# Row-maximum score tiles of two attention heads, placed side by side in the two row halves of TensorE's array

**Profiler page.** The page is one execution under the profiler, slowest core; times in us unless marked ns, Lnnn a source line. Parts: engine busy times, 40 slices in busy tenths (PEclk is TensorE's granted clock), DMA queues, the critical chain, the costliest instruction groups (busy, mean ns, idle before and its releaser), DMA issues.

```text
span 250.6 us, 8450 instructions; the slowest of 8 cores (246.1 to 250.6 us)
## 1 busy us (share of the span) xinstructions
PE 231.8 (93%) x3049; PEld 169.6 (68%) x3049; DVE 179.5 (72%) x317; ACT 151.2 (60%) x230; POOL 170.1 (68%) x136
## 2 busy tenths in 40 slices
PE   6389979899999999999999999999998699899995
PEld 6244426566666665675676557788998578889995
DVE  2758785858988878978888789765669379673333
ACT  0639766547666676765856756667553276577672
POOL 5646596969949687496784978895326146776562
PEclk9959999999999999999999999999999799999999
DMA  5823548704603803620610430000000000000000
GB/s 143 229 85 77 138 100 174 249 8 106 172 0 70 208 5 100 161 98 5 162 30 4 112 80 3 0 5 0 3 4 3 1 4 3 0 4 25 3 0 24
DMA packets 9975, 16.26 MB, mean 65 GB/s; under 512 B 1864, under 2 KB 5456, under 8 KB 9936
## 3 DMA queue, kind: packets, MB, share of 16 engines
q1 hardware_dynamic: 8960, 15.08, 23.2%
q10 hardware_dynamic: 976, 0.65, 1.2%
HBM read 7.06 MB, written 0.26 MB: 29 GB/s over the span
## 4 chain that ended last, share of the span: by engine, by line
PE 72%; DVE 10%; issue 6%; DMA 4%; ACT 3%; SPq 2%; POOL 2%; DVEq 1%; ACTq 0%; POOLq 0%
PE psum L524 10%; PE psum L520 9%; PE psum L484 9%; PE psum L561 5%; PE psum L559 5%; PE psum L563 5%; PE psum L730 2%; DMA xb<-x 2%; PE psum L732 2%; PE psum L731 2%; PE psum L711 2%; PE psum L708 2%; PE psum L707 2%; PE psum L449 2%; PE psum L452 2%
## 5 line engine op out<-in xcount | busy, mean ns | idle before, releaser
L1002 POOL TENSOR_TENSOR probs_lo<-probs 128x1024 f16<-128x1024 f32 x48 | 97.0, 2028 | 40.4 <-ACT probs L869 40.1
L1094 DVE TENSOR_REDUCE mcol<-psum 128x1 f32<-128x1024 f32 x64 | 77.1, 1219 | 14.9 <-PE psum L484 14.3
L869 ACT ACTIVATE probs<-psum 128x1024 f32<-128x1024 f32 x64 | 65.5, 1024 | 29.6 <-PE psum L520 27.1
L559 PE MATMUL psum<-v_ext,probs 128*128 128x65 f16 x512 | 54.2, 193 | 0.9 <-issue 0.9
L561 PE MATMUL psum<-v_ext,probs 128*128 128x64 f16 x512 | 54.1, 195 | 0.0
L563 PE MATMUL psum<-v_ext,probs_lo 128*128 128x65 f16 x512 | 54.0, 192 | 0.0
L559 PEld LDWEIGHTS psum<-v_ext,probs 128*128 128x128 bf16 x512 | 48.0, 97 | 6.8 <-issue 1.3
L561 PEld LDWEIGHTS psum<-v_ext,probs 128*128 128x128 bf16 x512 | 47.9, 98 | 5.4
L563 PEld LDWEIGHTS psum<-v_ext,probs_lo 128*128 128x128 f16 x512 | 47.8, 99 | 0.0
L1017 POOL TENSOR_TENSOR h_lo<-h 128x256 f16<-128x256 f32 x48 | 29.5, 626 | 15.8 <-ACT h L903 15.0
L524 PE MATMUL psum<-q_both,k_stack 128*128 128x512 f16 (+1 forms) x160 | 38.1, 336 | 0.8 <-DVE mcol L1094 0.7
(11 more groups left out here) (116 smaller groups left out, 435.8 us busy)
## 6 DMA issues: line engine op xcount, KB each, us to landing
stage<-late SPq DMA_DIRECT2D x9, 512.0 KB, 5.7
k_stack<-k_nat SPq DMA_DIRECT2D x28, 128.0 KB, 2.4
k_one<-k_nat SPq DMA_DIRECT2D x14, 128.0 KB, 2.6
q_both<-q_nat SPq DMA_DIRECT2D x14, 128.0 KB, 3.1
stage<-w_rest SPq DMA_DIRECT2D x3, 384.0 KB, 11.5
q_both<-q_nat SPq DMA_DIRECT2D x14, 64.0 KB, 2.1
xb<-x SPq DMA_DIRECT2D x2, 256.0 KB, 4.9
stage<-w_first ACTq DMA_DIRECT2D x1, 384.0 KB, 6.8
```

Source lines behind the costliest of these rows:

```text
L559: pe.matmul(o, ph, v[:, 0:HEAD + 1], start=(kt == 0 and t == 0), stop=False, skip_group_check=True)
L869: nc.scalar.activation(probs[:, g % RING, :], unit_banks(("scores", g)).rearrange("p a b -> p (a b)"), ACT.Exp, scale=SCALE).then_inc(s_ex ...
L1002: nc.gpsimd.tensor_tensor(probs_lo[:, g % RING, :], p, high_half(p), ALU.subtract).then_inc(s_lop, 1)
L1094: nc.vector.reduce_max(mcol[:, pair % 2, h, t:t + 1], unit_banks(("max", m)), AX.XY).then_inc(s_red, 1)
```

**Old kernel.**

- time, median of 3 runs: 250.75 us (250.21 to 251.64)
- the profiled execution, span of the slowest core: 250.6 us
- PE (matmul) busy: 231.8 us, 93%
- VectorE busy: 179.5 us, 72%
- GpSimd busy: 170.1 us, 68%
- ScalarE busy: 151.2 us, 60%
- chain that ended last: PE, VectorE: 72%, 10%

**Computes.**

```python
x = L0_attn_x                                        # (4, 1024, 128)
xn = _layernorm(x)
q, k, v = (einsum('bsd,dhk->bshk', xn, W) + b for W, b in ((Wq, bq), (Wk, bk), (Wv, bv)))   # H = 16, K = 64
attn = softmax(einsum('bqhk,bshk->bhqs', q, k) / 8, axis=-1)
y = xn + einsum('bqhk,hkd->bqd', einsum('bhqs,bshk->bqhk', attn, v), Wo) + bo
x = x + norm(y) * gamma + beta
x = x + moe_ffn(_layernorm(x))                        # 8 experts, hidden 512, top 2
```

**Change tried.** For the pairs 1 to 7, the tiles of maxima no longer multiply the 128-row operand of high and low query parts. They take the high part of the queries alone, straight from `q_nat`, where head 0 of the pair lies in partitions 0 to 63 and head 1 in 64 to 127, against the 64 rows of `k_stack` of that head. Two tiles, one of each head and of the same 128 queries, are issued together, their four matmuls in alternation, every second step instead of one tile a step, and both wait for a free unit first. The order of the tiles in a pair becomes head 0 and head 1 in turn, so that the transposes of maxima of either head wait for all eight tiles of the pair. The tiles run further ahead (12 and more instead of 9), `q_nat` gets a second buffer, two uses of bank 7 are exchanged, and in the step of a pair's first transpose of maxima the scores are issued ahead of it. Pair 0 keeps its tiles.

```diff
@@ -89,10 +89,10 @@
     p, s = divmod(g, STEPS)
     if p == 0:
         return [("proj", 2, "k0"), ("proj", 2, "k1"), ("proj", 2, "q"), ("rows", 0, 1), ("proj", 1, "v0"),
-                ("proj", 1, "v1"), ("rows", 1, 0), None][s]
+                ("proj", 1, "v1"), None, ("rows", 1, 0)][s]
     if p < SPLIT:
         return [("proj", p + 2, "k0"), ("rows", p, 1), ("proj", p + 2, "k1"), ("proj", p + 2, "q"),
-                ("ctx", p - 1, 0), ("rows", p + 1, 0), ("proj", p + 1, "v0"), ("proj", p + 1, "v1")][s]
+                ("ctx", p - 1, 0), ("proj", p + 1, "v0"), ("rows", p + 1, 0), ("proj", p + 1, "v1")][s]
     return {0: ("rows", SPLIT, 1), 2: ("rows", SPLIT + 1, 0), 3: ("proj", SPLIT + 1, "v0"),
             4: ("proj", SPLIT + 1, "v1"), 5: ("rows", SPLIT + 1, 1), 6: ("ctx", SPLIT - 1, 0),
             8: ("ctx", SPLIT, 0), 12: ("ctx", SPLIT + 1, 0), 16: ("ctx", SPLIT, 1)}.get(g - SPLIT * STEPS)
@@ -116,7 +116,7 @@
 
 
 FIRST_MAX = 6
-MAX_DONE = [7, 8, 9, 10, 12, 14, 15, 16]
+MAX_DONE = [7, 8, 10, 12, 14, 16, 16, 18]
 MAX_FASTER = 44
 
 
@@ -125,8 +125,16 @@
     def done(i):
         if i < 0:
             return FIRST_MAX
-        return MAX_DONE[i] if i < STEPS else min(i + 9 + max(0, min(i - MAX_FASTER, 4)), 8 * PAIRS)
+        if i < STEPS:
+            return MAX_DONE[i]
+        return min(i - i % 2 + 12 + 2 * max(0, (min(i, 48) - 43) // 2), 8 * PAIRS)
     return range(done(g - 1), done(g))
+
+
+def max_part(m):
+
+    pair, r = divmod(m, 8)
+    return (pair, r // 4, r % 4) if pair == 0 else (pair, r % 2, r // 2)
 
 
 
@@ -150,6 +158,12 @@
 def scores_first(g):
 
     return g < 2
+
+
+def scores_before_use(g):
+
+    use = through_bank7(g)
+    return scores_first(g) or bool(use and use[0] == "rows" and use[1] > 0 and use[2] == 0)
 
 
 def close_first(g):
@@ -222,7 +236,7 @@
         st, mv = sb("st", [P, KT, 6], F32), sb("mv", [P, KT, 2], F32)
         var_eps, rstd = sb("var_eps", [P, KT], F32), sb("rstd", [P, KT], F32)
 
-        q_nat, k_nat = sb("q_nat", [P, 2, QUERIES], F16), sb("k_nat", [P, 2, KEYS], F16)
+        q_nat, k_nat = sb("q_nat", [P, 2, 2, QUERIES], F16), sb("k_nat", [P, 2, KEYS], F16)
         q_both = sb("q_both", [P, STACKS, 2, 2, QUERIES], F16)
         q_stack, q_max = q_both[:, :, :, 0, :], q_both[:, :, :, 1, :]
         k_stack = sb("k_stack", [P, STACKS, 2, KEYS], F16)
@@ -387,11 +401,12 @@
                 b = pair % STACKS
                 sp.wait_ge(s_phi, PROJ_AT[pair, "q"] + 1)
                 for h in range(2):
-                    high = q_nat[h * HEAD:(h + 1) * HEAD, 0, :].unsqueeze(1).to_broadcast([HEAD, 2, QUERIES])
+                    high = q_nat[h * HEAD:(h + 1) * HEAD, pair % 2, 0, :].unsqueeze(1).to_broadcast([HEAD, 2, QUERIES])
                     sp.dma_start(q_both[0:HEAD, b, h, :, :], high).then_inc(s_kq[b], 16)
                 sp.wait_ge(*low_done((pair, "q")))
                 for h in range(2):
-                    sp.dma_start(q_stack[HEAD:P, b, h, :], q_nat[h * HEAD:(h + 1) * HEAD, 1, :]).then_inc(s_kq[b], 16)
+                    sp.dma_start(q_stack[HEAD:P, b, h, :],
+                                 q_nat[h * HEAD:(h + 1) * HEAD, pair % 2, 1, :]).then_inc(s_kq[b], 16)
 
             def first_q_max(h):
 
@@ -470,13 +485,28 @@
                     ins = pe.transpose(psum[:, i, t * P:(t + 1) * P], xn[:, QT * i + t, :], ident[:])
                 ins.then_inc(s_xT, 1)
 
+            def max_both_heads(m):
+                pair, _, t = max_part(m)
+                pe.wait_ge(*stacks_placed(pair))
+                pe.wait_ge(s_phi, PROJ_AT[pair, "q"] + 1)
+                for n in (m, m + 1):
+                    pe.wait_ge(*unit_free(("max", n)))
+                for i in range(2):
+                    for h in range(2):
+                        r = slice(h * HEAD, (h + 1) * HEAD)
+                        ins = pe.matmul(unit_banks(("max", m + h))[:, i, :], q_nat[r, pair % 2, 0, t * P:(t + 1) * P],
+                                        k_stack[r, pair % STACKS, h, i * 512:(i + 1) * 512], start=True, stop=True)
+                        if i == 1:
+                            ins.then_inc(s_mx, 1)
+
             def max_tile(m):
-                pair, h, t = m // 8, m // 4 % 2, m % 4
+                pair, h, t = max_part(m)
                 if pair > 0:
-                    pe.wait_ge(*stacks_placed(pair))
-                else:
-                    pe.wait_ge(*low_done((0, f"qh{h}")))
-                    pe.wait_ge(s_phi, PROJ_AT[0, f"k1h{h}"] + 1)
+                    if h == 0:
+                        max_both_heads(m)
+                    return
+                pe.wait_ge(*low_done((0, f"qh{h}")))
+                pe.wait_ge(s_phi, PROJ_AT[0, f"k1h{h}"] + 1)
                 if UNIT_BEFORE["max", m]:
                     pe.wait_ge(*unit_free(("max", m)))
                 b = pair % STACKS
@@ -486,7 +516,7 @@
                 ins.then_inc(s_mx, 1)
 
             def rows_of_max(pair, h):
-                pe.wait_ge(s_red, 8 * pair + 4 * h + 4)
+                pe.wait_ge(s_red, 8 * pair + 4 * h + 4 if pair == 0 else 8 * pair + 8)
                 pe.wait_ge(*bank7_free(("rows", pair, h)))
                 pe.transpose(psum[0:QT, 7, 0:P], mcol[:, pair % 2, h, :], ident[:]).then_inc(s_mt, 1)
 
@@ -632,7 +662,7 @@
             pe.wait_ge(*projection_read((0, "k1h1")))
 
             for g in range(TOTAL + LAG):
-                if scores_first(g):
+                if g < TOTAL and scores_before_use(g):
                     scores(g)
                 use = through_bank7(g)
                 if use and use[0] == "proj":
@@ -647,7 +677,7 @@
                     rows_of_max(use[1], use[2])
                 elif use and use[0] == "ctx":
                     transpose_ctx(use[1], use[2], use)
-                if g < TOTAL and not scores_first(g):
+                if g < TOTAL and not scores_before_use(g):
                     scores(g)
                 if g == TOTAL + LAG - 1:
                     transpose_x2(0)
@@ -813,7 +843,9 @@
 
                     act.wait_ge(*stacks_placed(pair - 1))
                 if piece == "q":
-                    nc.scalar.activation(q_nat[:, 0, :], src, ACT.Identity, bias=bias).then_inc(s_phi, 1)
+                    if pair >= 3:
+                        act.wait_ge(s_mx, 8 * (pair - 1))
+                    nc.scalar.activation(q_nat[:, pair % 2, 0, :], src, ACT.Identity, bias=bias).then_inc(s_phi, 1)
                 else:
                     c = int(piece[1])
                     nc.scalar.activation(k_nat[:, 0, c * 512:(c + 1) * 512], src, ACT.Identity,
@@ -955,7 +987,7 @@
                                             chunk32(k).rearrange("p (t h k) -> p t h k", t=4, h=2),
                                             ve[:, :, :, 0:HEAD], ALU.subtract).then_inc(s_plp, 1)
                     return
-                nat, o = (q_nat, 0) if piece == "q" else (k_nat, int(piece[1]) * 512)
+                nat, o = (q_nat[:, pair % 2], 0) if piece == "q" else (k_nat, int(piece[1]) * 512)
                 nc.gpsimd.tensor_tensor(nat[:, 1, o:o + 512], chunk32(k), nat[:, 0, o:o + 512],
                                         ALU.subtract).then_inc(s_plp, 1)
 
@@ -1080,14 +1112,14 @@
                 if pair >= 2:
                     dve.wait_ge(*(stacks_placed if piece == "q" else second_stacks_placed)(pair - 1))
                 if piece == "q":
-                    hi, lo, bias = q_nat[:, 0, :], q_nat[:, 1, :], pair_bias(pair, piece)
+                    hi, lo, bias = q_nat[:, pair % 2, 0, :], q_nat[:, pair % 2, 1, :], pair_bias(pair, piece)
                 else:
                     o = slice(int(piece[1]) * 512, (int(piece[1]) + 1) * 512)
                     hi, lo, bias = k_nat[:, 0, o], k_nat[:, 1, o], pair_bias(pair, piece)
                 nc.vector.scalar_tensor_tensor(lo, src, bias, hi, ALU.add, ALU.subtract).then_inc(s_plo, 1)
 
             def reduce_tile(m):
-                pair, h, t = m // 8, m // 4 % 2, m % 4
+                pair, h, t = max_part(m)
                 dve.wait_ge(s_mx, m + 1)
                 if t == 0 and pair >= 2:
                     dve.wait_ge(s_mt, ROWS_AT[pair - 2, h] + 1)
```

**Effect.** The kernel now needs 4.7% more time.

The changed kernel takes 262.91 us (median of 4 runs, 262.38 to 263.52) against 251.08 us before: 1.047 times as long, 95% interval 1.043 to 1.050. It is 11.8 us slower.

The account below looks back on a forecast made before the run. The prediction took TensorE's matmul stream to bound the middle of attention. 12 us saved less 2 us for drains and 4 us for waits left 6 us net, giving 244.8 us, with a range of 239.5 to 252.0 us.

Parts of the forecast that it names:

- 12 us saved: Maxima tiles on TensorE: 28 couples take 0.43 us instead of 0.86 us each; 12 us is the upper bound.
- 2 us lost in drains: Array entering and leaving its row halves: about a quarter of at most 9 us in all, 2 us.
- 4 us lost in waits: TensorE waiting for VectorE's paired reductions and for the later transposes of maxima, put at 4 us.
- TensorE set the pace: Middle of attention: TensorE's matmul stream is the limit, busy 29.8 and 29.9 of 30 us.
- the halves run at once: Two heads' matmuls in the two row halves: if they run at once, a couple takes 0.43 us, not 0.86.
- an upper figure of 0.3 us a couple: Drains on entering and leaving the halves: a couple loses up to 0.3 us of its 0.43, 9 us in all.
- VectorE at most 93% busy: VectorE in attention: 85% busy before, work unchanged; a stretch shortened by the full gain leaves it 93% busy.
- the burst of two reductions: VectorE: reductions of 1.22 us each now come in twos, 2.44 us, and PE will wait there.
- the units that it holds: PSUM: the two reductions of a couple hold two of three units; part of the 4 us of waits.
- the later transposes of maxima: TensorE: these need all eight tiles of a pair, so PE waits for them; part of the 4 us.

Follow-up runs that it names:

- couples alone: Kernel before with only its tile placing changed, two 128-row tiles after every second step instead of one after each: 259.0 and 260.2 us.

**Why the prediction was wrong.**

It forecast 244.8 us, faster, as the sum of 12 us saved, 2 us lost in drains and 4 us lost in waits. The kernel takes 262.9 us against 251.1 us before.

- **Right: TensorE set the pace, and the halves run at once.** Before, TensorE was busy for 29.8 and 29.9 us of two windows of 30 us. Four matmuls of 64 rows take 0.61 us together, where two of 128 rows took 0.59 us.
- **Mis-sized: the drains, put at 2 us in all.** The forecast took a quarter of an upper figure of 0.3 us a couple. A couple costs 0.64 us of TensorE's stream instead of 0.43 us, by the difference of steps with and without one, so 0.21 us are lost on each and 6 us on 28: three times the 2 us. What the halves really save is 0.22 us a couple, 6.2 us in all.
- **The step that failed: the waits behind VectorE, put at 4 us with VectorE at most 93% busy.** The forecast named the burst of two reductions, the units that it holds and the later transposes of maxima, but gave no working for the 4 us, and it left out what stands behind the burst. A busy share says how much work fits, not when it is due. TensorE's waits between 30 and 180 us grew from 3.8 to 17.6 us, while VectorE was busy for only 22.7 and 23.7 us of 30. Two reductions come at once and take 2.4 us; in the step behind them VectorE also owes the low part of a projection, which frees the only PSUM bank through which projections and transposes go. TensorE waited 10.4 us for that bank, which the forecast did not name, and 5.0 us for units under reduction.
- **The sum again.** 13.8 us more of waits less 6.2 us saved make 7.6 us; the spans differ by 10.1 us. The other 2.5 us are TensorE's own: from the first scores to the last pair (145.6 us before, 156.0 us after) its idle time rose from 4.0 to 18.1 us, but its busy time fell only from 141.6 to 137.8 us, by 3.8 us instead of 6.2. The time outside that stretch is the same to 0.3 us. The last 0.16 us of a matmul (378 ns long, 215 ns to the next) are covered by its successor only where one follows at once; 23 more waits leave up to 3.7 us of them uncovered, an estimate that no run tested.

The main cause of the slowdown is the pairing in time: VectorE's reductions, which came one a step, come as two in a row on an engine that each next step waits for. The kernel before with only its tiles placed in twos, at full 128 rows and with the same work on VectorE (busy for 176.7 us against 179.5), took 259.0 and 260.2 us instead of 251.1 us. The other way round, with the changed kernel's reductions cut to half of each tile (the maxima of the other half are left out), and TensorE's work, order and waits kept, the time fell from 262.9 to 254.9 us, 8.1 of the 11.8 us. The Trainium skill has the general form (TensorEngine Tiling (Array Packing), PSUM Bottleneck): tiling speeds up the matmuls, not the evacuation of PSUM. This case agrees: TensorE's part got cheaper by 0.22 us a couple, and VectorE's stayed at 1.22 us a tile.

A better order on VectorE doesn't cure it. With the low part put between the two reductions TensorE's waits for bank 7 fell (those of the context transposes from 5.1 to 2.2 us), and a middle pair of heads took 21.1 us instead of 22.2 (20.4 before). But near both ends of attention, where couples follow each other closely, its waits for units under reduction rose from 4.4 to 9.2 us, and the time stayed the same (261.2 against 260.4 us, medians of cores at full clock). Nor is it the array: the same schedule with full rows and no change of mode took 263.5 us, so that the 6.2 us saved hardly reach the end.

Another part lies elsewhere. The rest of the change, with single tiles of 128 rows, took 255.6 us on cores at full clock where the kernel before took 248.0 us. Of these 7.6 us, 3.8 to 5.0 stand in one pair of heads, with a wait of 2.6 us for a query operand that a DMA hadn't yet placed, since single tiles ask for it three steps earlier; the changed kernel, whose couples ask two steps earlier, doesn't show this wait. It does share with that run a wait of 1.6 us for the one bank, late in attention, which neither the kernel before nor the one with couples alone has. With half reductions 2.9 us of waits for the query operand appear on the slowest core, and 1.7 us for exponentials. How the remainder divides among the later transposes, the bank's new order and the earlier tiles stays open: no run separated them, and the costs of the parts don't add up to that of the whole.

**What to carry to other kernels.**

When one engine's work is batched to make it cheaper, look at what the batch hands to the next engine and what stands behind it there: a burst of 2.4 us on an engine that is 75 to 85% busy stopped a stream that had hardly waited (3.8 us in 150), where the same reductions spread evenly had cost it 0.7 us. Count the time from the burst to the next thing that someone waits for, step by step, and not only the shares of busy time. And a step from which work is taken out is also a shorter cover for a fixed turn-round, here of the one PSUM bank: with half reductions steps without a tile still waited 0.36 us for it.

**What the runs showed of the hardware.**

- Matmuls of 64 rows in the two row halves of the array ran at once: four of 512 columns in 0.61 us, against 0.59 us for two of 128 rows. With other matmuls of 128 rows before and behind, such a group took 0.54 us from its start to the next instruction and 0.12 us from the last instruction to its start; the net cost in the stream was 0.64 us against 0.86 us for the two tiles of 128 rows.
- A reduction of 128 x 512 float32 out of PSUM took 0.68 us on average (two in a row 1.28 us), one of 128 x 1024 1.22 us (two in a row 2.35 us).
- Issuing the DMA of the maxima from ScalarE's queue took 0.58 us (median of 16). With the copy of the maxima it stood ahead of an exponential in both kernels; only in the changed one did TensorE wait for exponentials, 1.3 us in three waits.
